# One mixture-of-experts kernel: SyncE issues an expert's down weights ahead of the next expert's up weights

## The chip, the cores and the metric

The kernel runs on one core of a Trainium2 chip. The metric is the device time of one launch in microseconds (us). Engines are named as in the profile: PE is TensorE (PEld its weight loads), DVE is VectorE, ACT is ScalarE, POOL is GpSimd, SP is SyncE, which here does nothing but issue DMAs. Sixteen DMA engines serve all queues; SP's transfers and POOL's indirect ones are on different queues.

## What is computed

Two layers act on x, 2048 rows (8 x 256) of 512 numbers. Each adds a gated attention and then a gated mixture of experts:

```python
x = x + tanh(g_xattn[0]) * L0_xattn(layernorm(x), ctx)      # full attention over ctx
x = x + tanh(g_ffn[0])   * L0_ffn(layernorm(x))             # 32 experts, 8 choices a row
x = x + tanh(g_xattn[1]) * L1_xattn(layernorm(x), ctx)
x = x + tanh(g_ffn[1])   * L1_ffn(layernorm(x))             # 8 experts, 2 choices, and a shared one
# L0_ffn, for each expert e with weights wgu (384 x 512) and wd (512 x 192):
g, u = split(x @ wgu.T);  y += (silu(g) * u) @ wd.T * combine[:, e]
# L1_ffn, for each expert: gates[:, e] * (gelu(x @ w1 + b1) @ w2 + b2)
```

With the inputs of the reference, each of the 32 experts of the first mixture is chosen by 188 to 336 rows.

## The kernel before

**Stages.** The attention of layer 0 runs to about 230 us of the profiled span, routing follows, and the first mixture of experts (called M0 in the code) runs from about 360 to 766 us. Then come the attention of layer 1, its routing with the shared expert, and the second mixture (M1), from about 998 us to the end. All is float32.

**Tiles of an expert.** Routing makes a list of rows for each expert, cut into tiles of 128 rows. In M0 an expert has 2 or 3 tiles (17 experts have 2, 15 have 3); 79 tiles and one of padding make 80. In M1 there are 36 tiles, 4 or 5 for an expert. The tiles run in one sequence over all experts.

**PE.** For tile g it transposes the gathered rows (L903), then does the first down product of tile g-2 (L1035, `down_first`), on every odd tile the rest of the down products of tiles g-3 and g-2 (L1040, `down_rest`), then transposes hidden values of tile g-1 (L1046) and multiplies tile g by the up weights (L1075). So an expert whose last tile is odd has its last down product two tiles later, and one whose last tile is even three tiles later. L1035 needs the expert's down weights. L1040 needs `wtail` too, a copy of a part of them that ACT makes (L725, `copy_tail`) as soon as they have landed. ACT's other work for a tile is the SiLU (L754) and the evacuation of the transposed rows (L715).

**DVE and POOL.** DVE multiplies the down product by the routing weight into buffer Y[g % 4] (L1588). POOL gathers the rows of a tile four buffers deep (L505, `take`) and adds the result of a tile to the rows in DRAM with an indirect DMA (L524, `add`). Its order is fixed: two gathers, for tiles g and g+1, then two adds, of tiles g-6 and g-5. Buffers 0 and 1 are shown as `Y` and `XG`, buffers 2 and 3 lie inside another tensor and are both shown as `XL`. An add waits for its result, for the landing of the add two tiles before it, and, when its tile begins a new expert, for the landing of the add just before it too, since two experts may have chosen the same row (`earlier_experts`). Within an expert a row occurs once, and its adds may overlap.

**SP, the queue that is changed.** Weights have two places each, so the weights of expert e+2 can be loaded when expert e is done with its place. `next_up(e, ...)` waits for the last up product of expert e and issues the up weights of e+2 (one DMA, 768 KB, L324). `next_down(e, ...)` waits for the last down product of e and issues the down weights of e+2 (three DMAs, 384 KB, L333). SP takes them strictly in turn, so a wait of one holds back the other. M1 uses the same function with L428 and L432, one DMA of 512 KB for each.

Of the kernel before, what the change touches and what calls it, by code (L numbers as in the profile page):

```python
# [41 lines left out]
def at(i, per, k):  # L42

    return i * per + k


def flamingo_kernel(nc, x, ctx, ctx_t, mask, gains, w_qkv, b_qkv, gate0, sim, w_up, w_down,
# [11 lines left out]
    with es:  # L59
# [249 lines left out]
        def _(sp):  # L309
# [43 lines left out]
            def load_weights(M, m, n_experts, load_up, load_down, parts=1):  # L353


                def done(e):
                    return sp.value_load(done_i[m][0:1, bass.ds(e, 1)], min_val=1, max_val=G0 + 1)

                def next_up(e, b, done_e, landed):
                    sp.wait_ge(M["up_mm"], done_e)  # L360
                    sp.sem_inc(places_free, 1)
                    sp.wait_ge(M["up_weights"], landed)
                    sp.sem_inc(places_free, 1)
                    load_up(e + 2, b)

                def next_down(e, b, done_e, landed):
                    sp.wait_ge(M["down_mm"], done_e)
                    sp.sem_inc(places_free, 1)
                    sp.wait_ge(M["down_weights"], landed)
                    sp.sem_inc(places_free, 1)  # L370
                    load_down(e + 2, b)

                next_up(0, 0, done(0), 32)
                with sp.Fori(0, (n_experts - 4) // 2) as i:
                    for b in range(2):
                        e, slot = i * 2 + b, (b + 1) % 2
                        next_up(e + 1, slot, done(e + 1), at(i, 32, 16 * b + 48))
                        next_down(e, b, done(e), at(i, 32 * parts, (16 * b + 32) * parts))
                e = n_experts - 4
                next_up(e + 1, 1, done(e + 1), 16 * (e + 3))  # L380
                next_down(e, 0, done(e), 16 * parts * (e + 2))
                next_down(e + 1, 1, done(e + 1), 16 * parts * (e + 3))

            sp.wait_ge(table_ok[0], 1)
            load_weights(M0, 0, E0, load_up0, load_down0, DOWN0)


# [57 lines left out]
            for t in range(3 * T // 4, T):  # L445
                store_out(t)
            load_weights(M1, 1, E1, load_up1, load_down1)
            quads1 = quads_of(sp, 1, G1)
            sp.wait_ge(rows0_stored, 16 * 4)
# [1290 lines left out]
```

## Time and profile before

| | us |
|---|---|
| median of 3 runs (1186.49 to 1188.95) | 1186.99 |
| the profiled execution's own time | 1178.64 |
| its span, first to last instruction | 1176.9 |
| M0's expert tiles, first L1075 to last add's landing | 364.3 to 765.6 |
| M1's expert tiles | about 998 to 1176 |

PE is busy for 1038.7 us (88% of the span), DVE 504.1, POOL 410.8, ACT 312.4. The mean granted TensorE clock is 0.94 of 2.4 GHz, and 1.00 in the main part of M0. SP's queue carries 90.36 MB, POOL's 51.56 MB. A share of busy time is an average over stages. The last wait in a stage is what sets its length, and to find it one has to go through the engines' own waits.

### The profile page before, as it was taken

The page shows a single profiled execution, that of the slowest core. Times are in us where ns is not written, and L with a number is a line of the kernel's source. Part 1 is how long each engine was busy: PE and PEld are TensorE (multiplying, and loading weights), DVE is VectorE, ACT ScalarE, POOL GpSimd, SP SyncE. Part 2 cuts the span into 40 slices and gives each one's busy share as a digit, 9 for nine tenths or more (in the row PEclk, how much of TensorE's full clock was granted, in tenths as well). Part 3 has the DMA queues.
Part 4 walks back from the last instruction along what each step waited for, and adds up shares of the span by engine and source line. Part 5 has one row for each costly group of instructions (what it writes and reads, how often), then busy time and mean ns, then how long its engine had stood idle before and what let it go on. Part 6 is the DMA issues. An engine that isn't in the chain of part 4 may idle for free.

```text
span 1176.9 us, 16746 instructions
## 1 busy us (share of the span) xinstructions
PE 1038.7 (88%) x3776; PEld 571.2 (49%) x3777; DVE 504.1 (43%) x1322; ACT 312.4 (27%) x678; POOL 410.8 (35%) x320
## 2 busy tenths in 40 slices
PE   6999999771397999999999999759989999989995
PEld 3555555340144555555555545346634444656663
DVE  5444443779861333333333333246651230444443
ACT  3322222240142222222222222143333212222221
POOL 1000120100002454655554655454170114465553
PEclk9999999895557999999999999979999999999999
DMA  9010101220003677788796877562232123476673
GB/s 298 36 36 36 36 36 53 86 76 1 9 0 89 157 196 176 175 219 208 175 219 155 205 173 189 116 242 107 89 129 86 39 108 130 97 181 142 135 162 51
DMA packets 65084, 142.76 MB, mean 121 GB/s; under 512 B 15895, under 2 KB 16023, under 8 KB 64544
## 3 DMA queue, kind: packets, MB, share of 16 engines
q1 hardware_dynamic: 38512, 90.36, 23.0%
q0 software_dynamic: 25984, 51.56, 22.7%
q10 hardware_dynamic: 560, 0.53, 0.1%
q8 instruction: 11, 0.18, 0.1%
q14 instruction: 17, 0.14, 0.0%
HBM read 105.63 MB, written 47.51 MB: 130 GB/s over the span
## 4 chain that ended last, share of the span: by engine, by line
PE 71%; DMA 11%; DVE 8%; issue 4%; ACT 2%; SPq 1%; DVEq 1%; POOLq 1%; POOL 1%; ACTq 0%
PE bank L1075 16%; PE bank L875 5%; PE bank L840 5%; PE bank L1206 5%; PE bank L1196 5%; PE bank L859 5%; PE bank L1035 5%; DMA wbuf<-w_down 4%; PE bank L903 4%; PE bank L1026 4%; PE bank L1008 3%; PE bank L1040 3%; PE bank L1149 3%; PE bank L1167 3%; PE bank L848 2%
## 5 line engine op out<-in xcount | busy, mean ns | idle before, releaser
L1075 PE MATMUL bank<-wbuf,XE 128*128 x640 | 223.8, 493 | 1.1 <-ACT XE L715 1.0
L1075 PEld LDWEIGHTS bank<-wbuf,XE 128*128 128x128 f32 x640 | 116.2, 192 | 67.5 <-issue 4.1
L1585 DVE TENSOR_TENSOR hm<-bank,sg 128x192 f32<-128x192 f32 x80 | 28.6, 358 | 160.4 <-ACT sg L754 160.4
L524 POOL DMA_INDIRECT x_d<-Y,si x40 | 64.1, 1603 | 90.7 <-issue 33.7
L1035 PE MATMUL bank<-wbuf,hT 128*128 x160 | 83.3, 603 | 6.2 <-DMA wbuf<-w_down 5.5
L524 POOL DMA_INDIRECT x_d<-XL,si x40 | 64.0, 1601 | 65.4 <-DMA x_d<-Y,si 20.9
L754 ACT ACTIVATE sg<-bank 128x192 f32<-128x192 f32 x80 | 26.5, 331 | 226.8 <-PE bank L1075 226.4
L715 ACT ACTIVATE XE<-bank 128x512 f32<-128x512 f32 x116 | 68.7, 592 | 20.4 <-PE bank L903 13.0
L1075 PE MATMUL bank<-cbuf,XE 128*128 x288 | 69.1, 383 | 2.8 <-ACT XE L715 2.8
L479 POOL TENSOR_TENSOR X<-X,vbg 128x512 f32 x16 | 16.7, 1062 | 151.7 <-DVE XL L1253 142.7
L1026 PE MATMUL bank<-cbuf,hT 128*128 x144 | 68.1, 595 | 1.6 <-issue 1.6
L505 POOL DMA_INDIRECT XG<-rows_d,gi x54 | 57.1, 1057 | 26.4 <-issue 13.5
L505 POOL DMA_INDIRECT XL<-rows_d,gi x54 | 57.3, 1061 | 22.7 <-issue 18.3
L875 PE MATMUL bank<-big,qkv 128*128 128x512 f32 x128 | 58.8, 614 | 3.0 <-DVE big L1291 3.0
L1075 PEld LDWEIGHTS bank<-cbuf,XE 128*128 128x128 f32 x288 | 51.9, 190 | 10.4 <-issue 4.7
L859 PE MATMUL bank<-qkv 128*128 128x512 f32 x128 | 56.2, 592 | 0.0
L1206 PE MATMUL bank<-wbuf,big 128*128 128x512 f32 x128 | 55.7, 594 | 0.3 <-DVE lg L1365 0.3
L1196 PE MATMUL bank<-XL,wbuf 128*128 128x512 f32 x128 | 55.9, 594 | 0.0
L1511 DVE COPY hT<-bank 128x256 f32<-128x256 f32 x80 | 33.9, 424 | 46.5 <-PE bank L1046 45.3
L1008 PE MATMUL bank<-hot_g,hot_p 128*128 128x162 f16 (+1 forms) x160 | 40.8, 431 | 14.7 <-DVE hot_p L1490 14.7
L591 POOL TENSOR_TENSOR Y<-Y,X 128x512 f32<-128x512 f32 x16 | 20.4, 1277 | 92.2 <-ACT Y L812 92.2
L1240 DVE BATCH_NORM_STATS2 stats<-X 128x6 f32<-128x512 f32 (+1 forms) x64 | 40.1, 681 | 23.1 <-DMA X<-x_d 12.3
(243 smaller groups left out, 1680.5 us busy)
## 6 DMA issues: line engine op xcount, KB each, us to landing
wbuf<-w_up SPq DMA_DIRECT2D x32, 768.0 KB, 6.1
cbuf<-w SPq DMA_DIRECT2D x16, 512.0 KB, 5.0
wbuf<-w_down SPq DMA_DIRECT2D x32, 192.0 KB
wbuf<-w_down SPq DMA_DIRECT2D x32, 128.0 KB
x_d<-X SPq DMA_DIRECT2D x8, 512.0 KB, 2.8
rows_d<-XL SPq DMA_DIRECT2D x4, 1024.0 KB, 6.0
cbuf<-ctx_t SPq DMA_DIRECT2D x8, 512.0 KB, 4.0
cbuf<-ctx SPq DMA_DIRECT2D x8, 512.0 KB, 3.5
```

The source lines that it names most:

```text
L505: pool.indirect_dma_start(out=XG[b][:, 0:width], out_offset=None, in_=rows, in_offset=bass.IndirectOffsetOnAxis(ap=index, axis=0), bounds_ ...
L524: pool.indirect_dma_start(out=dest, out_offset=bass.IndirectOffsetOnAxis(ap=si[b][:, 0:1], axis=0), in_=Y[b][:], in_offset=None, bounds_ch ...
L715: act.activation(XE[:], bank[0][:].rearrange("p (c q) -> p c q", c=KC), ACT.Copy).then_inc(M["xe_ready"], 1)
L840: mm = pe.matmul(bank[j][:], W[:, w, d, e * P:(e + 1) * P], rhs, start=(d == 0), stop=(d == TB - 1))
L859: mm = pe.matmul(bank[4 + j][:], qT[:, e, j * P:(j + 1) * P], kT[:, e, :], start=(e == 0), stop=(e == TB - 1))
L875: mm = pe.matmul(bank[d][:], v[:, k, d * P:(d + 1) * P], attnT[:, k, :], start=(k == 0), stop=(k == QT - 1))
L1008: mm = pe.matmul(bank[LIST_BANKS[m]][:, 0:G + 2], hot_p[b][:, :, k], hot_g[b][:, 0:G + 2, k], start=False, stop=False)
L1026: mm = pe.matmul(bank[3 + b][:], hT[0:size, k, :], wd(k), start=(k == 0), stop=(k == 1))
L1035: pe.matmul(bank[3 + b][:], hT[:, 2 * (b % 2), :], wd, start=True, stop=False)
L1075: mm = pe.matmul(bank[1][:, 0:width], XE[:, c, :], place(wu, e, c), start=(c == 0), stop=(c == KC - 1))
L1196: mm = pe.matmul(bank[(2, 5)[f % 2]][:], sw1_sb[:, c, f * P:(f + 1) * P], XT5[:, c, 4 * q * P:(4 * q + 4) * P], start=(c == 0), stop=(c == ...
L1206: mm = pe.matmul(bank[3 + t % 2][:], hT4[q % 2][:, f, t % 4 * P:(t % 4 + 1) * P], sw2_sb[:, f, :], start=(f == 0), stop=(f == KC - 1))
```

## The change

In the loop over experts, and in the piece behind it, `next_down(e)` now stands ahead of `next_up(e+1)`. Both mixtures use the function.

```diff
                 with sp.Fori(0, (n_experts - 4) // 2) as i:
                     for b in range(2):
                         e, slot = i * 2 + b, (b + 1) % 2
+                        next_down(e, b, done(e), at(i, 32 * parts, (16 * b + 32) * parts))
                         next_up(e + 1, slot, done(e + 1), at(i, 32, 16 * b + 48))
-                        next_down(e, b, done(e), at(i, 32 * parts, (16 * b + 32) * parts))
                 e = n_experts - 4
+                next_down(e, 0, done(e), 16 * parts * (e + 2))
                 next_up(e + 1, 1, done(e + 1), 16 * (e + 3))
-                next_down(e, 0, done(e), 16 * parts * (e + 2))
                 next_down(e + 1, 1, done(e + 1), 16 * parts * (e + 3))
```

Where SP's row of instructions enters the loop of M0 (`down_mm0` and `up_mm0` count PE's finished products), the piece of the difference reads:

```order
 L357 TENSOR_LOAD done_i
 L357 ISA x2
+L369 ISA [waits down_mm0]
+L333 ISA [waits down_weights0]
+L333 DMA wbuf<-w_down 96x512
+L333 ISA
+L333 DMA wbuf<-w_down 32x512
+L333 ISA
+L333 DMA wbuf<-w_down 64x512
+L357 ISA
+L357 TENSOR_LOAD done_i
+L357 ISA x2
 L362 ISA [waits up_mm0]
 L324 ISA [waits up_weights0]
 L324 DMA wbuf<-w_up 128x1536
```

The three down DMAs and the wait for the last down product now stand ahead of the wait for the last up product. PE, DVE, ACT and POOL keep every instruction in its place. At the end of M1's sequence, behind its loop, the two loads have changed places in the same way:

```order
-L428 DMA cbuf<-w 128x1024 [waits up_mm1,up_weights1]
+L432 DMA cbuf<-w 128x1024 [waits down_mm1,down_weights1]
 L357 TENSOR_LOAD done_i
 L357 ISA x2
-L432 DMA cbuf<-w 128x1024 [waits down_mm1,down_weights1]
+L428 DMA cbuf<-w 128x1024 [waits up_mm1,up_weights1]
```

There the load of a down matrix moves ahead of that of an up matrix of the same size.

## Rows read from the trace of the kernel before

**Rows 1.** Who waited for the down weights, whole span: us, times.

```profile
  ACT wtail L725: 38.0, 14
  PE bank L1035: 5.5, 10
```

**Rows 2.** The page's chain that ended last, shares by engine.

```profile
PE 71%; DMA 11%; DVE 8%; issue 4%; ACT 2%; SPq 1%; DVEq 1%; POOLq 1%; POOL 1%; ACTq 0%
```

**Rows 3.** Windows of M0: us, busy us and instructions by engine, clock, DMA.

```profile
382.00:730.00 348.00, 341.90 (x1289) 184.58 (x1289) 117.38 (x355) 95.11 (x252) 188.46 (x141) 1.00 0.78 188
730.00:766.00 36.00, 26.23 (x96) 13.04 (x92) 10.96 (x32) 7.31 (x15) 16.28 (x11) 0.94 0.53 115
```

**Rows 4.** Chain in order of time, an unhindered pair of tiles: start, us, what.

```profile
572.65 0.86 PE bank L1035 x2
...
577.96 0.86 PE bank L1035 x2
...
582.07 0.86 PE bank L1035 x2
```

**Rows 5.** Timeline of PE, up products of tiles 1 and 79: start, us, what.

```profile
370.90 2.84 PE L1075 MATMUL bank<-wbuf,XE 128*128 x8
...
750.06 2.75 PE L1075 MATMUL bank<-wbuf,XE 128*128 x8
```

**Rows 6.** Chain, a down load from its last DMA's issue to landing.

```profile
439.52 6.08 DMA wbuf<-w_down
```

**Rows 7.** Who waited for whom, POOL, 382 to 766: us, times, longest.

```profile
POOL x_d L524 <- issue: 46.2, 45, 9.2
POOL x_d L524 <- DMA x_d<-XL,si: 43.6, 13, 7.3
POOL x_d L524 <- DMA x_d<-Y,si: 41.6, 15, 7.5
```

**Rows 8.** Timeline of POOL, two pairs of adds: start, us, [idle before].

```profile
568.49 1.63 POOL L524 DMA_INDIRECT x_d<-XL,si  x1 [0.54 <-DMA x_d<-Y,si]
577.23 1.58 POOL L524 DMA_INDIRECT x_d<-XL,si  x1 [7.11 <-DVE Y L1588]
...
687.56 1.63 POOL L524 DMA_INDIRECT x_d<-XL,si  x1 [0.30 <-issue]
696.53 1.58 POOL L524 DMA_INDIRECT x_d<-XL,si  x1 [7.34 <-DMA x_d<-XL,si]
```

**Rows 9.** Timeline of DVE, the result written just ahead of 577.23.

```profile
576.10 0.74 DVE L1588 TENSOR_SCALAR Y<-bank,cw 128x512 f32<-128x512 f32 x1
```

**Rows 10.** Timeline of SP's queue, two down loads of three DMAs.

```profile
569.81 1.52 SPq L333 DMA_DIRECT2D wbuf<-w_down  x3
...
695.59 1.54 SPq L333 DMA_DIRECT2D wbuf<-w_down  x3
```

**Rows 11.** Timeline of PE, last down products ahead of those two loads.

```profile
564.43 0.59 PE L1040 MATMUL bank<-wbuf,hT 64*128 x1
...
689.66 0.59 PE L1040 MATMUL bank<-wbuf,hT 64*128 x1
```

**Rows 12.** Chain at the end of M0, adds from issue to landing.

```profile
744.84 4.89 DMA x_d<-Y,si
...
762.83 2.74 DMA x_d<-XL,si
```

**Rows 13.** Timeline of DVE, M0's last result.

```profile
757.74 0.74 DVE L1588 TENSOR_SCALAR XL<-bank,cw 128x512 f32<-128x512 f32 x1
```

**Rows 14.** The page's DMA issues: count, KB each, median us to landing.

```profile
cbuf<-w SPq DMA_DIRECT2D x16, 512.0 KB, 5.0
...
cbuf<-ctx SPq DMA_DIRECT2D x8, 512.0 KB, 3.5
```

**Rows 15.** Who waited for POOL's gathers in M0: us, times.

```profile
  PEld bank L903: 2.3, 3
```

**Rows 16.** Chain in M1, a gather from issue to landing.

```profile
1073.31 7.16 DMA XL<-rows_d,gi
```

## The prediction

> **What bounds the kernel now.** I read the views in this order: who waits for the weights that the change moves, whether PE has slack in that stage, and then POOL's own timeline, against the chain's verdict.
>
> Down weights are waited for: ACT waits 38.0 us for them in 14 places, PE 5.5 us in 10 [rows 1]. An unhindered pair of tiles takes PE 5.31 + 4.11 = 9.42 us (572.65 to 577.96 to 582.07) [rows 4]. From tile 1 to tile 79 are 39 pairs, 367.4 us by that pace, and the trace shows 750.06 - 370.90 = 379.2 us [rows 5]. So PE loses 11.8 us in M0. Besides the 5.5 us there are late copies of `wtail` behind ACT's waits, and 2.3 us of waits for gathers [rows 15], so at most 11.8 - 2.3 = 9.5 us hang on down weights. PE is busy for 341.9 of 348 us there [rows 3], and the chain gives PE 71% [rows 2]. Read so far, M0 is bound by PE and the change would be worth up to 9.5 us.
>
> POOL's timeline says otherwise. From 382 to 766 us POOL is busy for 188.5 + 16.3 = 204.7 us [rows 3], and its adds wait for 131.4 us in the three largest entries alone [rows 7]. The question is on what. Take the add at 577.23. The view blames DVE's result, since that ended last before it (576.10 + 0.74 = 576.84) [rows 8, 9]. But this add reads buffer `XL`, and that result went to `Y`, for a tile two places later. The add begins a new expert, so it had to wait for the landing of the add issued at 568.49. Of the 75 adds from tile 5 on I compared each with its own result, which had been ready for 1.5 to 13 us (each add starts 0.8 to 1.0 us behind the landing it waited for), and no gather from tile 8 on waited for anything but POOL itself. About 40 adds waited for an earlier add's landing. At the end it still holds: the last result is ready at 757.74 + 0.74 = 758.48 [rows 13], the add of that result goes out at 762.83, after the landing of the add of tile 77, and lands 2.74 us later, 765.57 [rows 12]; the next stage begins with that landing. **M0 ends by the chain of POOL's adds and their landings. PE runs beside it**, between 1.5 and 13 us ahead, and is held by late gathers when it gets further ahead.
>
> **The change, part by part.**
>
> *Stalls on down weights.* Before, a down load is issued behind the up load and shares its queue: in [rows 6] the last of the three DMAs takes 6.08 us to land. 384 KB alone should take 2.6 to 3.8 us, an estimate in proportion to 512 KB in 3.5 and 5.0 us [rows 14]; I take 3.2. After, SP issues when the last down product ends: L1040 ends at 564.43 + 0.59 = 565.0, the load went out at 569.81 [rows 10, 11]. Of M0's 30 loads, counted so, 17 go 4.4 to 5.0 us earlier, 7 go 8.5 to 9.5 us earlier (an expert of 3 tiles after one that ended on an odd tile), and 6 keep their time, 5 of which are still freed of the up load ahead of them. Nearly all of PE's and ACT's waits should go. Worth to the end of M0: 0 us, because POOL's chain does not wait for PE. If that reading were wrong, -9.5 us. I take 0.
>
> *Up loads held back.* In 5 places (expert e ends on an even tile, e+1 has 2 tiles) the last up product of e+1 comes before the last down product of e. The up load then goes out about 5 us later than now, as it waits for the down product and for three issues. It has two or three tiles (9.4 us or more) before its use, against about 6 us to land. PE may stall for 0 to 2 us in one of them, under POOL's cover. Cost 0, bounds 0 and 2 us.
>
> *Queue past which it moves.* Only SP's own queue. The loop's instructions are the same ones in another order. 0 us.
>
> *Collisions with the adds.* This is the term that reaches the end. An add with weights beside it lands late: issued at 568.49, it is waited for until 577.23, and POOL starts such an add about 1.0 us after the landing, so it took about 7.8 us; an add with no weights in flight took 4.89 us [rows 8, 12]. The surcharge is 2.9 us. Less the 1.6 us of issue, the add was exposed for 6.2 us, which makes 0.47 us for each microsecond of weights beside a waited-for add. I laid the 3.2 us of each down load over the adds for which POOL waits, at its place before and at its new one, with POOL's times held. Two examples: the load of 569.81 lay with 2.8 us over the add of 568.49, and issued at 565.3 it is through by 569.8, before that add has got past its issue: 0. The load of 695.59 lay over no waited-for add, and issued at 690.6 (L1040 ends at 690.25) it lies with all 3.2 us over the add of 687.56, waited for until 696.53 [rows 8, 10, 11]. All 30 together: 52.4 us of overlap before, 45.9 us after. A load thrown down at random would meet 181 us of such adds in 383, in all 45 us. So the place before was worse than chance and the new one is about chance: -6.5 x 0.47 = **-3.1 us**. The bounds: from chance alone the sum of 30 overlaps of 0 to 3.2 us scatters by about 30^0.5 x 1.4 = 7.7 us, which is 3.6 us of time, once the new times of POOL and PE push each other about. So -6.7 to +0.5 us.
>
> *M1.* No row shows a wait for its weights. Its six moved loads of 512 KB can meet a gather: one that did took 7.16 us [rows 16]. Loads that are split meet one fewer or one more of them, 2 to 3 us above the 4.89 us of a clean indirect DMA in M0 [rows 12], partly covered. I take 0, bounds -1.5 and +1.5.
>
> **Sum:** 0 + 0 + 0 - 3.1 + 0 = -3.1 us. In the profiled execution 1178.6 - 3.1 = 1175.5. The median is 8.4 us above that run, and I carry the difference over unchanged: 1187.0 - 3.0 = **1184.0 us**.
>
> **Rivals.**
>
> *Collisions stay as they are: 1187.0.* POOL's chain is the bound, and what the moved loads free they take elsewhere. For it: the overlap after is at the level of chance, and where the up load stands alone it still meets the adds. The bytes are the same. The Trainium skill ("DMA: Bandwidth & Descriptors", Queues, rings and completion order) says that a DMA engine takes turns between its queues packet by packet. By that rule a microsecond of weights costs an add the same wherever it stands, and a mere shift gives nothing. Against it: my count of 52.4 against 45.9.
>
> *PE was the bound: 1187.0 - 9.5 = 1177.5.* For it stand the chain's 71% and PE's 98% busy. Against it, each add whose result had long been ready.
>
> *Slower: earlier loads meet adds that landed clean, 1190.3.* The mechanism is that of the load of 695.59: a load now goes out in the middle of a scatter on which POOL waits, and since PE runs further ahead the same happens again and again at the same phase. Price: 1.5 us for each full meeting (3.2 x 0.47). It decides from the point where the meetings gained are more than two ahead of those lost; at +7 us of overlap, as large a swing as I forecast the other way, it is +3.3 us.
>
> *It does not do what it says: 1187.0.* Down loads might still wait, if the wait for the down product ends no earlier. L1040 ends 4.8 us before the issue in the first example, so only the 6 places named keep their time.
>
> **How the numbers follow.** Forecast (fewer collisions, 1184.0, own range 1180.3 to 1186.5) 0.47; collisions as before 0.33; PE the bound 0.06; slower by collisions 0.12; no effect 0.02. A measurement of this kernel tells 0.2%, 2.4 us, from no change. The forecast reaches into the band of no change, and the second rival into faster, about as much each way, so: faster 0.53, same 0.35, slower 0.12. Range: from 1178.0, close to the case of PE, to 1189.0, within the slower case; what is left out has about 0.15.
>
> **What would show it.** ACT's wait for w_down falls from 38.0 us to under 5, PE's from 5.5 to under 1. PE's waits for gathers rise from 2.3 us to 5 or more, since PE runs into POOL's pace. Adds still leave later than their results by 1.5 to 15 us. M0's last add lands at 762 to 764 us of the span. The steps are wrong if M0 ends 6 us or more earlier (then PE was the bound), if ACT still waits for w_down, or if the time of M0 stays and that of M1 moves.

## The result and the profile after

| | before | after | ratio |
|---|---|---|---|
| timed, median (range), us | 1186.74 (1185.32 to 1188.95) | 1172.71 (1172.10 to 1176.34) | 0.9887 (0.9861 to 0.9912) |
| profiled execution, us | 1178.64 | 1176.34 | |
| tile 1 to tile 79 on PE, us | 379.2 | 370.0 | |

The kernel became 14.0 us faster by the medians, 13.4 us (10.4 to 16.5) by the ratio, where I had forecast 3 us and a range that ended at 1178. The two profiled executions differ by only 2.3 us, because the one of before was quick for its kernel (the timed runs beside it took 1185.32 us or more) and the one of after is the slowest of its four. M0 is 9 us shorter in the trace. The first gather comes 2.3 us later, and 4.6 us more lie behind M0, where the kernels do nearly the same and where the profiles of either order scatter by over 7 us (411.3 to 418.8). So the stage is read by PE's tiles, and the whole by the timed medians.

SP's queue does what the change says. These are its issues in the timeline after, in the stretch of [rows 10] (start, us, what):

```profile
562.39 1.52 SPq L333 DMA_DIRECT2D wbuf<-w_down  x3
565.35 0.36 SPq L324 DMA_DIRECT2D wbuf<-w_up  x1
571.86 1.50 SPq L333 DMA_DIRECT2D wbuf<-w_down  x3
574.79 0.35 SPq L324 DMA_DIRECT2D wbuf<-w_up  x1
```

The down load leaves 3 us ahead of the next up load. From its first issue to its landing event, taken one by one for M0's 30 loads, the median down load took 7.0 us before and 5.3 us after. The up loads took 5.9 and 5.8 us.

PE's tiles 1 and 79 after, in PE's timeline, answer to [rows 5]:

```profile
372.44 2.84 PE L1075 MATMUL bank<-wbuf,XE 128*128 x8
...
742.40 2.75 PE L1075 MATMUL bank<-wbuf,XE 128*128 x8
```

That is 370.0 us against 367.4 us for 39 unhindered pairs: PE loses 2.6 us where it lost 11.8. Its waits from 358 to 772 us (who waited for whom: us, times, longest) answer to [rows 1, 15]. The first entry shown is the start of M0, 5.8 us before; `...` stands for waits of the next stage:

```profile
...
PE bank L903 <- DMA XG<-rows_d,lst_i: 5.7, 1, 5.7
PE bank L1075 <- ACT XE L715: 1.0, 1, 1.0
...
PE bank L1035 <- issue: 0.7, 1, 0.7
PE bank L1075 <- DMA wbuf<-w_up: 0.4, 1, 0.4
PE bank L1046 <- DVE hm L1585: 0.4, 1, 0.4
PE bank L1035 <- DMA wbuf<-w_down: 0.3, 1, 0.3
```

No wait for a gather is left in the loop, neither of PE nor of PEld, which had waited 2.3 us before [rows 15], and a single one of 0.4 us for an up load that is held back. ACT's entry in the same view fell less than forecast:

```profile
ACT wtail L725 <- DMA wbuf<-w_down: 23.6, 26, 3.7
```

Most of those are no late load. In 25 of the 30 experts the landing lay more than 5 us before ACT's copy. The copy also waits for the product that frees `wtail`. All down loads count on one semaphore, and the event that the view names there belongs mostly to a later expert's load, which had begun to arrive. Before, 13 experts' first copies started 0.3 us behind the landing of their own load, after only 4.

The windows answer to [rows 3] (us, then busy us and instructions of PE, PEld, DVE, ACT and POOL, clock, DMA share, GB/s):

```profile
382.00:730.00 348.00, 347.08 (x1322) 189.83 (x1321) 121.19 (x368) 97.00 (x255) 193.76 (x146) 1.00 0.78 193
730.00:766.00 36.00, 18.57 (x68) 8.97 (x66) 9.69 (x28) 5.95 (x11) 12.98 (x9) 0.81 0.57 127
```

PE was busy for 341.90 of these 348 us and is now for 347.08. POOL, too, gets more done in the same time. The chain at the end of M0 answers to [rows 12]:

```profile
749.81 5.29 DMA x_d<-Y,si
...
755.93 2.74 DMA x_d<-XL,si
```

The last add lands at 758.67, 6.9 us earlier than before. It lands 16.3 us behind the start of tile 79 on PE, where before it was 765.57 - 750.06 = 15.5 us. POOL's waits from 382 to 760 us answer to [rows 7]:

```profile
POOL x_d L524 <- issue: 41.0, 47, 8.0
POOL x_d L524 <- DMA x_d<-XL,si: 32.6, 12, 6.2
POOL x_d L524 <- DMA x_d<-Y,si: 29.4, 12, 7.3
POOL x_d L524 <- DVE Y L1588: 22.5, 5, 5.9
```

The three entries that I had added up as POOL's bound fell from 131.4 to 103.0 us, and nothing on POOL had been changed.

### The profile page after: what moved, and what is told of

Its sections match the earlier page's. It is cut to its first block, busy times and chain, and to the rows that moved or that the text cites. A ratio compares the mean times of both kernels' runs of the same rounds, so it can differ in the third digit from the quotient of the medians.

```text
span 1174.6 us, 16745 instructions
## 1 busy us (share of the span) xinstructions
PE 1039.4 (88%) x3775; PEld 573.4 (49%) x3777; DVE 503.3 (43%) x1322; ACT 312.8 (27%) x678; POOL 410.1 (35%) x320
## 4 chain that ended last, share of the span: by engine, by line
PE 73%; DMA 10%; DVE 7%; issue 4%; ACT 2%; POOLq 1%; DVEq 1%; POOL 1%; SPq 0%; ACTq 0%
PE bank L1075 17%; PE bank L875 5%; PE bank L840 5%; PE bank L1206 5%; PE bank L1196 5%; PE bank L859 5%; PE bank L1035 5%; PE bank L903 4%; PE bank L1026 4%; PE bank L1008 3%; PE bank L1040 3%; DMA x_d<-XL,si 3%; PE bank L1149 3%; PE bank L1167 2%; PE bank L848 2%
## 5 line engine op out<-in xcount | busy, mean ns | idle before, releaser
L505 POOL DMA_INDIRECT XG<-rows_d,gi x54 | 57.0, 1055 | 25.6 <-issue 12.8
L1240 DVE BATCH_NORM_STATS2 stats<-X 128x6 f32<-128x512 f32 (+1 forms) x64 | 40.1, 680 | 24.1 <-DMA X<-x_d 13.4
```

The costliest lines, as they stand in the source:

```text
L505: pool.indirect_dma_start(out=XG[b][:, 0:width], out_offset=None, in_=rows, in_offset=bass.IndirectOffsetOnAxis(ap=index, axis=0), bounds_ ...
```

## The experiments

Each ratio is against runs of the kernel before that were timed beside it on the same chip. Their median was 1183.83 us for before_again, m0_only, m1_only and pe_held, 1184.16 for after_again, pool_slow and the two no_adds kernels, and 1185.63 for late_down, pool_slow_old, pool_slow3 and small_up. "PE" is the time from tile 1 to tile 79 as in [rows 5], "M0" that from the first gather's issue to the last add's landing.

| kernel | order | timed us | ratio (95%) | PE | M0 |
|---|---|---|---|---|---|
| before | old | 1186.74 | | 379.2 | 407.2 |
| before_again | old | 1183.34 | 0.9987 (0.9963 to 1.0011) | 382.4 | 410.0 |
| m1_only | old in M0 | 1183.37 | 0.9996 (0.9969 to 1.0024) | 384.5 | 412.4 |
| pool_slow_old | old | 1183.81 | 0.9996 (0.9969 to 1.0024) | 376.6 | 404.6 |
| after | new | 1172.71 | 0.9887 (0.9861 to 0.9912) | 370.0 | 398.0 |
| after_again | new | 1175.79 | 0.9919 (0.9892 to 0.9946) | 368.5 | 397.1 |
| m0_only | new in M0 | 1172.61 | 0.9913 (0.9887 to 0.9939) | 368.4 | 396.3 |
| pool_slow | new | 1175.75 | 0.9914 (0.9879 to 0.9948) | 369.6 | 398.3 |
| pool_slow3 | new | 1175.84 | 0.9916 (0.9882 to 0.9949) | 368.5 | 397.6 |
| late_down | new, issued late | 1179.45 | 0.9954 (0.9933 to 0.9975) | 375.4 | 402.5 |
| pe_held | new, PE held | 1187.91 | 1.0039 (1.0022 to 1.0057) | 385.0 | 412.2 |

M0 less PE is 27 to 29 us in every row: M0 and PE's tiles get longer and shorter together. That alone would be so too if POOL set the pace and held PE, so which of the two leads has to be tested by slowing each alone.

### Which mixture, and how much a repeat differs

before_again is the kernel before, after_again the changed one. m0_only and m1_only keep the new order in one mixture:

```diff
+                        if m == 0:       # m1_only: m == 1
+                            next_down(e, b, done(e), at(i, 32 * parts, (16 * b + 32) * parts))
                         next_up(e + 1, slot, done(e + 1), at(i, 32, 16 * b + 48))
-                        next_down(e, b, done(e), at(i, 32 * parts, (16 * b + 32) * parts))
+                        if m != 0:       # m1_only: m != 1
+                            next_down(e, b, done(e), at(i, 32 * parts, (16 * b + 32) * parts))
```

> The kernel before once more, for a second profile of it: 1186 to 1188 us, ratio 1.00. Theory S: M0's last add lands 407 us, plus or minus 3, after its first gather is issued, as in the first profile. If the first profile, at 1178.6 us, was an unusually good execution of M0, it is 411 us or more.

> The new order in the first mixture alone; the second keeps the old one. Theory S (in M0 the chain of POOL's adds and their landings sets the end, and the moved loads hit fewer of them) and theory P (PE's stalls on down weights were on the path) both put the gain in M0: 12 to 14 us below before. If the profiled M0, which ends 9 us sooner, is all there is, and the rest of the 14 us comes from M1, it is 8 to 10 us below.

> The new order in the second mixture alone. S and P: within 1.5 us of before. If M1 holds what M0's 9 us leave of the 14 us: 3 to 5 us below before.

> The changed kernel once more, beside the others of this group: 1172 to 1175 us, M0 396 to 399 us from first gather to last landing.

M0 alone gives 10.3 us (7.2 to 13.4), the full change in its repeat 9.6 us (6.4 to 12.8), M1 alone nothing (-2.8 to 3.7). With the first result's 13.4 us the new order in M0 is worth about 11 us. The old order's waits, from 358 to 772 us, are these in before_again and in m1_only (where the lines stand 6 further on):

```profile
PE bank L1035 <- DMA wbuf<-w_down: 7.2, 8, 1.9
...
ACT wtail L725 <- DMA wbuf<-w_down: 38.1, 16, 4.2
```

```profile
PE bank L1041 <- DMA wbuf<-w_down: 9.5, 9, 2.3
```

So the profiled execution that I predicted from was mild: PE lost 379.2 - 367.4 = 11.8 us in it, and 15.0 and 17.1 us in the two others of the old order. (In the old order with more work for POOL, further down, it lost 376.6 - 367.4 = 9.2 us, so the spread is wide.) With the new order it loses 2.6, 1.1 and 1.0 us.

### PE held back, with the new order kept

In M0, PE's `down_first` and ACT's `copy_tail` also wait for the up load that the old order had ahead of the down load. The queue, its order and its bytes stay as after; the moments of the loads move with PE. In its trace the down weights of an expert landed 1.9 us or more before the first copy that needs them, so that wait is not what holds PE here.

```diff
             load_weights(M0, 0, E0, load_up0, load_down0, DOWN0)
+            sp.wait_ge(M0["up_weights"], 16 * E0)
+            sp.sem_inc(M0["up_weights"], 16)
...
                 act.wait_ge(M0["down_weights"], (e + 1) * (16 * DOWN0))
+                act.wait_ge(M0["up_weights"], e * 16 + 32)
...
                 pe.wait_ge(M0["down_weights"], (e + 1) * (16 * DOWN0))
+                pe.wait_ge(M0["up_weights"], e * 16 + 32)
```

> The new order in both mixtures, but in M0 PE's first down product of a tile and ACT's copy of the tail also wait for the next expert's up weights, which land about when the down weights landed before. So PE and ACT are held as before while the loads stay at their new places. S: 1172 to 1175 us, as the changed kernel, with adds still later than their results. P: the gain is gone, 1184 to 1189 us. Between the two if each has a part.

The gain is gone, and more: 1.0039 (1.0022 to 1.0057). PE's and ACT's waits in M0:

```profile
PE bank L1039 <- DMA wbuf<-w_up: 11.2, 5, 2.7
...
ACT wtail L728 <- DMA wbuf<-w_up: 30.5, 6, 6.2
```

M0's 80 adds took 5.75 us from issue to landing on average, as short as after (5.76), not as before (5.95). So the collisions had got their improvement, and the stage was still as long as PE, 385.0 us, made it. This is the run that decides. Against after_again PE became 16.5 us longer and M0 15.0 us. No gather was waited for, so POOL did not hold PE, and yet all but 6 of the 75 adds from tile 5 on still went out 2 us and more behind their results.

### POOL given more to do

If the chain of adds and landings set the pace, work put in front of each add, behind its waits, would lengthen M0. pool_slow writes zeros on POOL, pool_slow3 numbers, and pool_slow_old is pool_slow with the old order. The values are not used.

```diff
                     pool.sem_inc(adds_begun, 1)
+                    if m == 0:
+                        pool.memset(idle_cols[:, 0:256], 0.0).then_inc(idled, 1)
+                        # pool_slow3: pool.iota over [128, 512] in float16
```

> The changed kernel with a memset of 128x256 on POOL in front of each of M0's 80 adds, behind its waits, about 0.35 us each (a memset of 128x544 took 0.54), 28 us in all. Theory S (POOL's chain of adds sets the end of M0): every add is on that chain, so M0 grows by 25 to 30 us, to about 425. Theory P (PE's pace sets it, and POOL follows at a distance that it can make up in the runs of aligned experts of two tiles): POOL takes it out of its waits for landings, M0 grows by 0 to 5 us, PE keeps its 367 to 369 us from tile 1 to tile 79.

> The changed kernel with about 1.0 us of POOL work (an iota of 128x512) ahead of each add of M0, 80 us in all. Theory P: POOL's slack is finite; a chain with 32 landings of 4.9 us and all of POOL's own work adds up to about 325 us without collisions, 405 with the iotas, against PE's 368, so M0 grows by 30 to 50 us, and PE now waits for gathers. If POOL had slack without end, 0; if it was all chain, 80.

> The kernel before with the memset of 128x256 ahead of each add of M0, which in the changed kernel cost M0 about 1 us for 26 us or more of added work. Theory P: M0 as in the kernel before, 408 to 414 us, 1183 to 1188. Theory S (POOL's chain sets the end in the kernel before, though not in the changed one): M0 20 us or more longer.

The pages' groups of the added work, for pool_slow, pool_slow3 and pool_slow_old (busy us, mean ns, idle before):

```profile
L529 POOL MEMSET idle_cols<- 128x256 f32 x80 | 39.2, 490 | 94.5 <-issue 50.1 <-DVE Y L1594 17.8 <-DMA x_d<-Y,si 15.5
```

```profile
L529 POOL IOTA idle_cols<- 128x512 f16 x80 | 58.6, 732 | 83.7 <-issue 43.8 <-DVE Y L1594 21.6 <-DVE XL L1594 11.7
```

```profile
L529 POOL MEMSET idle_cols<- 128x256 f32 x80 | 40.1, 502 | 100.9 <-issue 71.9 <-DMA x_d<-XL,si 16.8 <-DMA x_d<-Y,si 11.5
```

39.2 us and even 58.6 us of work vanish: M0 takes 398.3 and 397.6 us beside 397.1 in after_again, and the timed ratios are 0.9914 and 0.9916 beside 0.9919. The old order hides 40.1 us as well (0.9996). POOL's timeline in pool_slow shows that the work does stand in the add's way (start, us, what, idle before):

```profile
573.62 0.31 POOL L529 MEMSET idle_cols<- 128x256 f32 x1 [4.69 <-DVE Y L1594]
574.39 1.58 POOL L530 DMA_INDIRECT x_d<-XL,si  x1 [0.46 <-issue]
```

The add starts 0.77 us behind the start of the memset, and that lateness does not add up over the tiles. In front of the added work POOL still sat idle for 94.5 and 83.7 us, where after_again has 147.0 us in front of its adds: part of the waiting had been replaced by work. POOL is not the bound, in either order. For pool_slow3 I had expected M0 to grow by 30 to 50 us, and it did not. That sum, a chain of 325 us against PE's 368, would still have asked for about 15 us with the 58.6 us that were really added, so it was wrong too.

### What the adds and the place in the queue have to do with it

no_adds_old and no_adds_new write 512 bytes from M0's result instead of adding it. The experts' results are then missing, and M1 routes other rows, so only M0 is compared (390.7 us in the old order, 391.3 in the new; timed in all: 1184.33 and 1183.02 us).

```diff
+                    if m == 0:
+                        pool.dma_start(small_d[b:b + 1, :], Y[b][0:1, 0:128]).then_inc(scat[b % 2], 16)
+                        return
```

> The kernel before, with M0's adds replaced by a 512-byte plain write each, so the experts' results are left out of the rows and M1's tiles are others; only M0 is read, and this kernel against the next. POOL's chain is gone. Theory S: M0 falls to PE's own time, about 370 + 25 us, or less if the down weights now land sooner for want of traffic. Theory P: PE still loses 5 us or more on down weights behind up weights, and M0 ends 8 to 12 us later than in the next kernel.

> The changed kernel with the same adds left out. Both theories: PE takes 367 to 369 us from tile 1 to tile 79. Against the old order without adds: theory P -5 to -12 us in M0. Theory S: about the same, since PE was not what the change helped, -0 to -5.

I had expected the new order to stay ahead of the old one by 5 to 12 us here. It does not: PE takes 367.6 us in both, the unhindered pace. Without the adds' traffic the median down load lands in 5.3 us in the old order (7.0 with it) and 4.3 us in the new (5.3), and PE waits for neither. The stalls of the kernel before thus need both, the old order of the loads and the adds beside them.

late_down has the new order in the queue, but in M0 the down load waits until the last up product of e+1 too, so that it goes out when it did before:

```diff
-                def next_down(e, b, done_e, landed):
+                def next_down(e, b, done_e, landed, up_done=None):
+                    if up_done is not None and m == 0:
+                        sp.wait_ge(M["up_mm"], up_done)
+                        sp.sem_inc(places_free, 1)
                     sp.wait_ge(M["down_mm"], done_e)
```

> The changed kernel, but in M0 a down load also waits until the next expert's last up product is done: it goes out when it did in the kernel before, only ahead of the up load in the queue. It tells the place in the queue from the earlier time of issue. Theory P (PE sets the pace and the gain is the stalls on down weights): the load lands in about 4 us and not 7.5, before PE wants it, so at least 8 of the 12 us of M0 stay: PE 368 to 372 us from tile 1 to tile 79, 1173 to 1178 us. If the earlier issue is what counts: PE 378 or more, 1183 to 1187.

By its ratio it gains 5.5 us (3.0 to 7.9), the full change 9.6 in its repeat, and PE loses 8.0 us, halfway between the 14.6 of the old order on average and the 1.6 of the new. I had expected more of it to stay, 368 to 372 us for PE, and it took 375.4. So about half of the gain comes with the place ahead of the 768 KB and the rest with the earlier issue. That rest is not a wait for down weights, for which PE waits 0.3 us. In the loop the largest waits are for late gathers (PEld 5.7 us in 6 places, PE 2.5 us in 4), so here POOL does hold PE back now and then. No run shows why an earlier issue removes these waits. From PE's waits:

```profile
PE bank L906 <- DMA XG<-rows_d,gi: 1.6, 2, 1.2
PE bank L1078 <- DMA wbuf<-w_up: 1.2, 2, 1.0
```

small_up loads only the first quarter of M0's up weights from expert 2 on, the rest of the place keeping old weights:

```diff
-                sp.dma_start(wup[:, b:b + 1, :, :], w_up[bass.ds(e, 1), :, :, :].rearrange("e p c f -> p e c f")).then_inc(
+                c = KC if isinstance(e, int) and e < 2 else 1
+                sp.dma_start(wup[:, b:b + 1, 0:c, :], w_up[bass.ds(e, 1), :, 0:c, :].rearrange("e p c f -> p e c f")).then_inc(
```

> The changed kernel with only the first quarter of M0's up weights loaded from expert 2 on (192 KB of 768; the up products use stale weights for the rest, and M1's tiles change). Theory: an add that meets an up load lands right behind that load, which ties POOL to PE's progress. Without it adds land in 4.8 to 5.2 us on average and not 5.8, and POOL runs up to its results: the mean distance from result to add falls from 6.3 us to 4 or less and 10 or more adds wait for their results. M0 itself within 2 us of 397, since PE sets the pace.

Two of its four executions took 2636 and 2763 us, which I can't explain. The other two took 1173.8 and 1174.0 us. In the profiled one PE takes 367.6 us. With a quarter of the up bytes beside the adds they take 5.0 us from issue to landing on average and leave 3.2 us behind their results, and at least 13 of them now wait for their own result. That was expected. POOL waits less for landings, 26.0 and 25.9 us, and M0, 394.2 us, is only 3 to 4 us shorter than after:

```profile
POOL x_d L525 <- DMA x_d<-XL,si: 26.0, 12, 4.7
POOL x_d L525 <- DMA x_d<-Y,si: 25.9, 12, 4.5
POOL x_d L525 <- issue: 18.1, 20, 9.0
POOL x_d L525 <- DVE XL L1589: 18.1, 11, 6.8
```

## Why the prediction was wrong

**The step that failed** is the verdict on stalls: "M0 ends by the chain of POOL's adds and their landings. PE runs beside it", and from it "Worth to the end of M0: 0 us, because POOL's chain does not wait for PE". The rival that I gave 0.06, PE as the bound, was right. Its sign was named in advance, and came: M0's last add landed 6.9 us earlier, and by PE's tiles the gain is 9.2 us.

The reading behind it was true and proves less than I took from it. Each add did leave after its result had long been ready (mean 6.8 us before, 6.1 after, at most 13.4 in the two). But that distance stays within a band over 80 tiles. An engine that sets the pace falls further and further behind its supplier until it holds it back, here by late gathers, and those cost PE 2.3 us in 380. I had that number in [rows 15] and used it only to trim a bound. That the adds waited for landings told what a step waited for and not that the sum of steps was full: 39 to 59 us of POOL work fitted in, and pe_held's stalls went through.

A view that I had read before the prediction pointed the same way, and I let POOL's timeline overrule it. In the program's chain, between 375 and 770 us, landings of down weights had 12.6% and those of adds 7.2%. Between 382 and 730 us the same chain gives these shares by line, for the kernel before and for the kernel after:

```profile
by line: PE bank L1075 40.2%; PE bank L1035 15.0%; DMA wbuf<-w_down 14.3%; PE bank L1040 9.0%; PE bank L903 6.6%; PE bank L1046 4.5%; issue 3.4%; SPq L333 2.0%; DMA XL<-rows_d,gi 1.6%; DMA x_d<-XL,si 1.4%; SPq L324 0.5%; SPq L357 0.5%; POOL
```

```profile
by line: PE bank L1075 43.3%; PE bank L1035 14.7%; PE bank L1040 9.2%; DMA x_d<-XL,si 7.5%; PE bank L903 7.3%; PE bank L1046 5.0%; DMA x_d<-Y,si 4.4%; issue 3.6%; DMA wbuf<-w_down 1.8%; DMA wbuf<-w_up 1.8%; POOLq L530 0.8%; SPq L333 0.6%; P
```

Landings of down weights are 14.3% of it before and 1.8% after, those of adds 1.4% before. But another execution of the same kernel gives another chain: for before_again it runs much further through the adds (19.3% and 12.4%), and down weights have 6.6%. So this view alone proves nothing either. PE's own time over many tiles against its unhindered pace does, as the table of experiments shows.

**The size of the right rival.** "At most 11.8 - 2.3 = 9.5 us hang on down weights" was worked out from one execution that lost little. Over three profiles of either order PE's loss fell from 14.6 to 1.6 us on average, 13 us. The waits for gathers, which I left out of that sum, went as well. So the rival's 1177.5 us was still above the 1172.71 measured.

**Up loads held back, 0 (0 to 2).** Right: one wait of 0.4 us on PE.

**Collisions, -3.1.** The direction was right and the term was not on the path. The mean add landed in 5.76 us instead of 5.95, and pe_held has that without the gain. The figure was reckoned "with POOL's times held", a condition that holds only if POOL is the bound. The Trainium skill ("DMA: Bandwidth & Descriptors", Queues, rings and completion order) says that a DMA engine takes turns between queues packet by packet. The small change of 0.2 us in an add agrees with that and doesn't test it. It is a rule for two queues, and the time lay in when and in what order the loads of one queue went.

**M1, 0.** Right: 0.9996 (0.9969 to 1.0024) for the change in M1 alone.

**The signs.** PE's wait for w_down fell from 5.5 to 0.3 us, as named. PE's waits for gathers were to rise to 5 us or more and went to none: the clearest sign, beside M0's end, that PE doesn't run into POOL's pace. ACT's entry was to fall below 5 us and is 23.6, for the reason given with it, so as a sign it was badly chosen.

**What stays open** is how POOL makes up for work that stands in front of its adds. In the landing events of the profile after, 37 adds leave while an up load is still on its way and past their issue. 32 of them land 0.2 to 2.6 us behind the landing of that load, 3 later and 2 before it. Over three profiles of the new order, adds that start 5 to 7 us before the load's landing land 1.3 us behind it (median), and those that start 3 to 4 us before it land 1.9 us behind it: of about 2.2 us of later start they lose 0.7. That fits pool_slow and pool_slow3, and small_up in part, where POOL comes up to the results. No run moved an add against its load directly, so as the cause it is argued and not shown. Open too is why PE's loss under the old order varies between 12 and 17 us from one execution to the next, and why late gathers come back in late_down.

## What to carry to other kernels

Which of two engines sets a stage's pace is told by who holds the other back, and by how much in sum; where the waits leave it open, slow each engine alone and see which one moves the end. An engine whose steps wait for DMAs can still have a tenth of the stage in slack, so add up its neighbour's loss against an unhindered pace before calling that stall free. In one DMA queue put first the load that is needed first: a down load of 384 KB behind 768 KB landed in 7.0 us, and ahead of it in 5.3. Take the size of a stall from two or three profiles, since here it varied between 12 and 17 us.

## What the runs showed of the hardware that I had not expected

- Up to 58.6 us of POOL's work, 0.73 us in front of each of 80 adds behind its waits, cost M0 nothing that could be measured.
- The same loads behind the same queue partner take longer when indirect adds run on the other queue: the median down load behind an up load 7.0 us with them, 5.3 without.
- A load placed ahead of the larger one gained 1.7 us, and the larger one, now behind it, lost nothing: its median was 5.9 us before and 5.8 after. It did lose where the small load was also issued late: 6.8 us in late_down.
